# Depthwise convolution on eight 64x32 TensorE tiles, with 512-channel input sets and 21 residual places

## What was changed

The convolution's input layout changes: a set is now 16 rows of all 512 channels (4 MB, four transfers), with channel pairs dealt round four input tiles k, and partitions 64r to 64r+63 holding the pairs of output tile r. A tap becomes eight matmuls of 64 rows x 32 columns, which write quarter k of the partitions of bank r. Three ring buffers of 4 MB replace five of 2 MB. GpSimd adds no taps. VectorE adds three taps to each set of image 0, none to the own image's sets but the last two (two taps and the product). ScalarE sums all inputs of the own image from the ring and none from residuals. Channels are brought back to natural order by a permutation matmul, and by a strided copy when rows are transposed for the upsampling. The two Gram halves share a bank. There are 21 residual places instead of 19; each residual load waits only for what lies in its place, and the 11 that do not fit are all loaded after the 14th store.

```diff
-REF_SHARE = (3, 4, 3, 4, 3, 4, 3, 3, 3, 3, 3, 3, 3, 4, 3, 4)
-OWN_SHARE = (0, 4, 0, 4, 0, 4, 4, 0, 4, 4, 4, 3, 4, 3, 3, 4)
-REF_POOL = (2, 0, 0, 0, 2, 1, 2, 1, 2, 2, 2, 1, 2, 1, 2, 1)
-OWN_POOL = (0, 0, 0, 0, 0, 0, 0, 0, 0, 0, 1, 2, 1, 2, 2, 1)
+KT = 4
+R2, Q = 2, 64
+J = Q // 2
+SHARE = (3,) * REF + (0,) * (OWN - 2) + (2, 2)
-XBUF = 5
-XIN = 2 * (XR + 1) * W
-SUMMED = 9
-SLOTS = 2 * SUMMED + 1
+XBUF = 3
+XIN = KT * (XR + 1) * W
+SLOTS = 21
+RELOAD = 14
...
-        strips = [x.rearrange("(t i c) (s r) w -> t c i s (r w)", t=TILES, i=2, r=XR) for x in (x_ref, x_own)]
+        sets = [x.rearrange("(q k i) (s h) w -> s k q i (h w)", k=KT, i=2, h=XR) for x in (x_ref, x_own)]
...
-                sp.dma_start(xin[:, g % XBUF, :, 1:XR + 1, :].rearrange("c i r w -> c i (r w)"),
-                             strips[im][t, :, :, s, :]).then_inc(x_in[g % XBUF], 16)
+                for k in range(KT):
+                    sp.dma_start(xin[g % XBUF][:, k, 2 * a + 1:2 * b + 1, :].rearrange("c r w -> c (r w)"),
+                                 sets[g // S][g % S, k, :, :, 2 * a * W:2 * b * W]) \
+                        .then_inc(x_tail[k] if a > 0 else x_in[g % XBUF][k], 16)
...
             for r in range(SLOTS):
-                if r == EARLY_SLOT:
-                    sp.wait_ge(sums_done, STEPS)
-                    sp.wait_ge(km_done, 1)
-                    sp.wait_ge(conv_ps, BOTH)
+                free_place(r)
                 load_residual(*outputs[r])
             for q in range(2 * STEPS):
                 store(*outputs[q])
-                n = q - 2 + SLOTS
-                if q >= 2 and n < 2 * STEPS:
-                    sp.wait_ge(stored[n % SLOTS], 16 * slot_dmas(*outputs[n - SLOTS]))
-                    load_residual(*outputs[n])
+                if q == RELOAD - 1:
+                    for n in range(SLOTS, 2 * STEPS):
+                        sp.wait_ge(stored[n % SLOTS], 16 * slot_dmas(*outputs[n - SLOTS]))
+                        load_residual(*outputs[n])
...
-                for i in range(2):
-                    if shared(g) and last:
-                        mm = pe.matmul(half(g, i), cst[:, C_SEL:C_SEL + G],
-                                       dve_sum(g, i),
-                                       start=False, stop=True)
-                        continue
-                    tap = pe_taps(g)[n]
-                    ky, kx = ALL_TAPS[tap]
-                    dst = half(g, i)
-                    mm = pe.matmul(dst[:, :, 1:] if kx == 0 else dst, taps[:, 2 * t + i, tap, :],
-                                   tap_input(g, i, ky, kx), start=n == 0, stop=last)
+                for k in range(KT):
+                    if n == 0:
+                        arrived(pe, u, k)
+                    for r in range(R2):
+                        dst = tile_sum(u, r, k)
+                        mm = pe.matmul(dst[:, :, 1:] if kx == 0 else dst, taps[Q * r:Q * (r + 1), k, 3 * ky + kx, :],
+                                       tap_input(u, k, ky, kx)[Q * r:Q * (r + 1)], start=n == 0, stop=last)
...
+            def sum_unit(u):
+                pe.wait_ge(tap_done, taps_before(u + 1))
+                for k in range(KT):
+                    for r in range(R2):
+                        mm = pe.matmul(conv_sum(u, r)[J * k:J * (k + 1)], cst[Q * r:Q * (r + 1), C_SEL:C_SEL + J],
+                                       summed(u, k)[Q * r:Q * (r + 1)], start=False, stop=True)
+                mm.then_inc(conv_ps, 1)
...
+            def natural_order():
+                pe.wait_ge(cmean_ready, 1)
+                perm = cst[:, C_PERM:C_PERM + P]
+                pe.matmul(ps[:, PS_SMALL, SM_NAT:SM_NAT + TILES * K], perm,
+                          sorted_member[:, :, :].rearrange("c t k -> c (t k)"), start=True, stop=True)
...
-                    own_conv(KM_TAPS)
                     dve.wait_ge(km_dve, 2 * it + 3)
...
+            def added_taps(u):
+                for pair in ((0, 1), (2, 3)):
+                    if u >= REF:
+                        for k in pair:
+                            own_product(u, k)
+                    for n in range(SHARE[u]):
+                        for k in pair:
+                            added_tap(u, n, k)
...
-                if e < SUMMED:
-                    sum_residual(e)
+                if e == 0:
+                    sum_inputs(ALL - 1)
```

More of the change, by code:

```diff
@@ L64 @@
 WARM_GATES = 3, 3, 3
-C_ID, C_U, C_COEF = 0, 128, 256
+C_SEL = 0
+C_WD = C_SEL + J
+C_BN = C_WD + 9 * KT
+C_WC = C_BN + 4 * 2 * TILES
+C_WU = C_WC + N * N
+C_FIRST = C_WU + 2 * TILES
+C_ID = C_FIRST
+C_U = C_ID + P
+C_COEF = C_U + W
 C_SEED = C_COEF + H
@@ L80 @@
 C_A1 = C_A0 + P
-C_ALL = C_A1 + P
+C_PERM = C_A1 + P
+C_ALL = C_PERM + P
+SMALL = 480
 UP = (2 * HC) / (HC - 0.5)
[L87 to L91, removed]
+PS_UP, PS_GRAM, PS_T, PS_SMALL = 0, 4, 5, 7
+PS_WIDE, PS_FEAT, PS_MORE = 4, 5, 4
+GR_COUNT = 2 * P
+SM_MEAN, SM_SUM, SM_START, SM_BLK, SM_GATE, SM_NAT = 0, 8, 16, 32, 96, 112
 MO_ODDS, MO_NK, MO_X, MO_IN, MO_OUT = 0, 64, 72, 80, 88
@@ L183, in build @@
         gdiag = early(P)
+        klt, keq = (early(K * K).rearrange("p (k m) -> p k m", k=K) for _ in range(2))
         spread = early(3 * TILES * P).rearrange("p (v t c) -> p v t c", v=3, t=TILES)
         gsum = early(TILES * TILES * P).rearrange("p (a c) -> p a c", a=TILES)
+        ring_at[2] = low_end[0]
+        early(XIN)
+        late_tables = low_end[0]
+        taps = early(KT * 9 * J).rearrange("p (k n g) -> p k n g", k=KT, g=J)
+        acc = early(2 * KT * CN).rearrange("p (a k n) -> p a k n", a=2, k=KT)
+        xp = early(2 * TILES * CN).rearrange("p (a t n) -> p a t n", a=2, t=TILES)
+        ring_at[0] = low_end[0]
+        early(XIN)
+        xin = [ring(at) for at in ring_at]
         junk = xp[:, :, :, :].rearrange("p a t n -> p (a t n)")
-        assert above[0] >= 0
-        EARLY_SLOT = above[0] // SLOT
+        assert low_end[0] == (SLOTS - 1) * SLOT
         interp = sb("interp", [P, XR, W])
@@ L293, in build @@
         weights_in = sem("weights_in")
-        taps_ready = [sem(f"taps_ready{t}") for t in range(TILES)]
+        taps_ready = sem("taps_ready")
         pads_ready = sem("pads_ready")
@@ L297, in build @@
         bn_root = sem("bn_root")
-        x_in = [sem(f"x_in{r}") for r in range(XBUF)]
+        x_in = [[sem(f"x_in{r}_{k}") for k in range(KT)] for r in range(XBUF)]
+        x_tail = [sem(f"x_tail{k}") for k in range(KT)]
         halo = sem("halo")
@@ L417, in conv_strip, with shared_before @@
[L417 to L436, removed]
+        def shared_before(u):
+            return sum(SHARE[v] > 0 for v in range(u))
@@ new lines, in taps_before, with tap_number, chunks_of, pixels @@
+        def taps_before(u):
+            return KT * sum(SHARE[:u])
+        def tap_number(u, n, k):
+            return taps_before(u) + 2 * SHARE[u] * (k // 2) + 2 * n + k % 2 + 1
+        def chunks_of(u):
+            g, a, b = PIECES[u]
+            return range(CHUNKS // S * g + a * WC // P, CHUNKS // S * g + b * WC // P)
+        def pixels(u):
+            return (PIECES[u][2] - PIECES[u][1]) * WC
+        def conv_strip(u, t):
+            g, a, b = PIECES[u]
+            at = (g - S) * CN
+            return conv[:, t, at + a * WC:at + b * WC]
@@ new lines, in conv_sum, with summed, tap_input, arrived @@
+        def conv_sum(u, t):
+            return ps[:, 2 * (u % 2) + t, 0:pixels(u)]
+        def summed(u, k):
+            return acc[:, u % 2, k, 0:pixels(u)]
+        def tap_input(u, k, ky, kx):
+            g, a, b = PIECES[u]
+            r = slice(2 * a + ky, 2 * b + ky - 1, 2)
+            return xin[g % XBUF][:, k, r, 1:W - 2:2] if kx == 0 else xin[g % XBUF][:, k, r, kx - 1:W:2]
+        def arrived(eng, u, k):
+            g, a, b = PIECES[u]
+            if a > 0:
+                eng.wait_ge(x_tail[k], 16 * sum(PIECES[v][1] > 0 for v in range(u + 1)))
+            else:
+                eng.wait_ge(x_in[g % XBUF][k], 16 * (g // XBUF + 1))
@@ L495, in _, with free_place @@
+            sp.dma_start(cst[:, 0:C_FIRST], consts[:, 0:C_FIRST]).then_inc(tables_in, 16)
+            for u in range(ALL):
+                load_piece(u)
+                if u == 1:
+                    sp.dma_start(cst[:, C_FIRST:], consts[:, C_FIRST:]).then_inc(setup_in, 16)
             for tile, src in ((wg[:, :, :], w_guide), (wgx[:, :, :], w_guide_x), (wf[:, :, :], w_fuse)):
                 sp.dma_start(tile, src).then_inc(weights_in, 16)
+            def free_place(r):
+                first, end = r * SLOT, (r + 1) * SLOT
+                if first <= ring_at[1] < end:
+                    sp.wait_ge(conv_ps, LAST_OF[SETS - 3] + 1)
+                    sp.wait_ge(sums_done, LAST_OF[SETS - 3] - REF + 1)
+                    sp.wait_ge(halo, SETS - 2)
+                if first <= ring_at[1] + XIN < end:
+                    sp.wait_ge(km_done, 1)
+                if first <= ring_at[2] < end:
```

(174 more changed lines are left out.)

509 lines of the change are left out of this document (167 added, 342 removed).

## The program it belongs to

```python
# layer 0, per image b
x = depthwise_conv(sx, w_down, stride 2, 3x3, pad 1, groups=256)  # 2 inputs per group -> (b, 256, 64, 64)
xs = minmax_normalise(x[0].reshape(256, 4096))                    # image 0 alone
labels = kmeans(xs, K=8, iters=10)                                # channels are the points
slabel = rank of each cluster by the std of its mean map
v5 = mean of x over the channels of each cluster                  # (b, 8, 64, 64)
mu, var = gmm_fit(v5 over pixels, N=2, iters=10)                  # per image and cluster
gate = sigmoid(sum(mu ordered by var * w_conv))[:, slabel]
up = repeat(gate * x + x, 2, channels) * w_up
x1 = bilinear_up_x2(up) + sx
# layer 1
y = relu6(w_guide @ mean(x1 over pixels)); y = w_fuse @ y
out = x1 + relu6((y - bn_mean) * rsqrt(bn_var + eps) * gamma + beta)
```

## The kernel as it stood

| what | value |
|---|---|
| runs | 490.17, 512.95, 488.37 us (median 490.17) |
| profiled execution, its span | 489.1 us (slowest core; the others 479.0 to 484.8) |
| granted TensorE clock, mean of the two dies | 0.928, 0.923 of full |
| busy | PE 76%, DVE 65%, ACT 56%, POOL 24% |
| bytes moved | 135.85 MB, 277 GB/s over the span |
| share of the chain that ended last | PE 37%, DMA 30%, DVE 9%, ACT 7% |
| L811 (tap matmuls), L804 (adding the summed taps) | 528 and 112 matmuls |
| L572 (GpSimd adds), L646 and L626 (ScalarE products) | 74.9 us; 41.7 and 33.0 us busy |

### Profiler output for the unedited kernel

The page is one execution under the profiler, slowest core; times in us unless marked ns, Lnnn a source line. Parts: engine busy times, 40 slices in busy tenths (PEclk is TensorE's granted clock), DMA queues, the critical chain, the costliest instruction groups (busy, mean ns, idle before and its releaser), DMA issues.

```text
span 489.1 us, 6038 instructions; the slowest of 8 cores (479.0 to 489.1 us)
## 1 busy us (share of the span) xinstructions
PE 371.3 (76%) x1906; PEld 227.7 (47%) x1906; DVE 316.1 (65%) x846; ACT 273.1 (56%) x400; POOL 118.6 (24%) x119
## 2 busy tenths in 40 slices
PE   0767999989889999998989999999777777740000
PEld 0212544434534545332238888888666665630000
DVE  2667988878678888988755554346777777752000
ACT  4444688776448273477815666332777778851000
POOL 0403368666000000017860000000333333300000
PEclk9978999999989999999999999787999999995555
DMA  7999999999936372999729999301899999999995
GB/s 194 316 335 322 339 330 341 321 340 325 345 141 224 122 281 98 311 317 337 269 100 300 336 345 341 129 0 49 318 324 314 316 318 328 346 350 353 350 372 212
DMA packets 20543, 135.85 MB, mean 278 GB/s; under 512 B 2464, under 2 KB 3744, under 8 KB 5152
## 3 DMA queue, kind: packets, MB, share of 16 engines
q1 hardware_dynamic: 20512, 135.47, 81.6%
HBM read 101.91 MB, written 33.55 MB: 277 GB/s over the span
## 4 chain that ended last, share of the span: by engine, by line
PE 37%; DMA 30%; DVE 9%; ACT 7%; SPq 4%; issue 3%; ACTq 2%; POOL 0%; DVEq 0%; POOLq 0%
DMA out<-slots 15%; PE ps L811 10%; PE ps L860 8%; DMA slots<-x_own 6%; DMA bnp<-bn 5%; DMA slots<-x_ref 4%; PE ps L932 3%; PE ps L964 3%; SPq L492 2%; DVE ps L1162 2%; PE ps L891 2%; PE ps L1059 2%; PE ps L905 2%; DVE slots L1162 2%; PE ps L804 2%
## 5 line engine op out<-in xcount | busy, mean ns | idle before, releaser
L811 PE MATMUL ps<-slots 128*64 128x504 f32 (+1 forms) x528 | 138.3, 651 | 18.3 <-DMA slots<-x_ref 14.3
L1162 DVE SCALAR_TENSOR_TENSOR ps<-slots,wd,ps 128x512 f32<-128x512 f32 x116 | 78.7, 750 | 33.5 <-ACT ps L626 32.4
L1502 DVE SCALAR_TENSOR_TENSOR slots<-ps,scale,slots 128x1024 f32<-128x1024 f32 x62 | 76.8, 1279 | 25.1 <-PE ps L1059 18.9
L572 POOL TENSOR_TENSOR slots<-slots 128x504 f32<-128x504 f32 (+1 forms) x60 | 74.9, 1278 | 47.0 <-ACT slots L646 31.6
L1059 PE MATMUL ps<-interp,pairs 128*128 128x256 f32 x256 | 61.4, 393 | 25.0 <-DVE slots L1502 25.0
L811 PEld LDWEIGHTS ps<-slots 128*64 128x64 f32 x528 | 37.2, 141 | 89.7 <-issue 85.9
L748 ACT ACTIVATE slots<-slots,shift 128x2048 f32<-128x2048 f32 x31 | 62.1, 2003 | 16.5 <-DVE slots L1502 10.8
L1059 PEld LDWEIGHTS ps<-interp,pairs 128*128 128x128 f32 x256 | 48.9, 196 | 34.3 <-issue 27.9
L588 POOL TENSOR_TENSOR interp<-cst 128x1024 f32<-128x1024 f32 x16 | 30.0, 1897 | 141.9 <-PE ps L1059 141.7
L626 ACT ACTIVATE ps<-slots,wd 128x512 f32<-128x512 f32 x48 | 33.0, 718 | 34.6 <-DMA slots<-x_ref 27.0
L860 PE MATMUL ps<-conv,cst 128*128 128x256 f32 x168 | 45.9, 420 | 0.0
(11 more groups left out here) (208 smaller groups left out, 412.2 us busy)
## 6 DMA issues: line engine op xcount, KB each, us to landing
slots<-x_ref SPq DMA_DIRECT2D x16, 2048.0 KB, 19.1
slots<-x_own SPq DMA_DIRECT2D x16, 2048.0 KB, 12.3
slots<-x_own SPq DMA_DIRECT2D x27, 1024.0 KB, 19.4
out<-slots SPq DMA_DIRECT2D x27, 1024.0 KB, 22.3
slots<-x_own SPq DMA_DIRECT2D x4, 960.0 KB, 9.4
out<-slots SPq DMA_DIRECT2D x4, 960.0 KB, 4.7
late_slot<-x_own SPq DMA_DIRECT2D x1, 1024.0 KB, 5.0
out<-late_slot SPq DMA_DIRECT2D x1, 1024.0 KB, 24.6
```

The costliest lines, as they stand in the source:

```text
L572: pool.tensor_tensor(dst, of, dst, ALU.add).then_inc(pool_tap_done, 1)
L811: mm = pe.matmul(dst[:, :, 1:] if kx == 0 else dst, taps[:, 2 * t + i, tap, :], tap_input(g, i, ky, kx), start=n == 0, stop=last)
L1162: dve.scalar_tensor_tensor(dst, tap_input(g, i, ky, kx), wd[:, 2 * t + i, k:k + 1], so_far, ALU.mult, ALU.add).then_inc(tap_done, 1)
L1502: m = dve.scalar_tensor_tensor(dst, up[:, at], scale[:, 2 * t + i:2 * t + i + 1], dst, ALU.mult, ALU.add)
```

## Measured

Change in run time: -2.7%.

| | before | after |
|---|---|---|
| median of the runs, us | 493.76 (488.37 to 512.95) | 477.46 (476.82 to 504.7) |
| ratio | | 0.9731, 95% interval 0.9668 to 0.9793 |
| profiled execution, slowest core | 489.1 us | 475.4 us |
| cores, us | 479.0 to 489.1 | 466.5 to 475.4 |
| GB/s over the span | 277 | 285 |

A ratio of 0.9731 is 13 us of 490 us saved, where 23 us were forecast. Four events of every core's trace divide the span; the columns are medians of the eight cores, and in brackets the slowest core (5 before, 1 after). The mixture starts where VectorE begins the pass that writes `rows`, and the last stage starts with the first residual add.

What follows compares the result with a forecast made beforehand. Outside the serial stages the prediction took transfers as the bound, at 331 GB/s. From 490 us it took 17 us for an earlier mixture and 6 us for resident residuals: 467 us, between 452 and 488 us.

Steps and rivals of the forecast that it cites:

- Eight tiles run together, a unit costs about 1.0 us: Convolution on TensorE: a new unit, eight matmuls for 512 channels with twice the data, takes about 1.0 us.
- the rival of 1.9 us a unit: Convolution: row halves do not run together, a unit costs 1.9 us, kernel about 565 us; chance of slower by over 2%: 0.15.
- The reference stage stays bound by transfers, k-means keeps its 4.8 us: Reference stage: 12.7 us of transfers a set stay the bound; k-means: the period stays 4.8 us.
- The last two sets land by 224 us, so the mixture begins 17 us earlier, near 234 us: End of convolution: transfers need not stop from about 199 us; some 10 us of work follow the last arrival; 17 us saved.
- The mixture keeps its length, with no residual sums in it: Mixture: its length stays about 95 us, with no residual sums in it.
- Two more residuals resident are worth 6 us: Last stage: two more resident residuals take away 2.1 MB at 314 GB/s, saving 6 us.
- the terms for tiles that do not run together: Added times: reference stage 22 us, eleven k-means steps 32 us, last four sets some 30 us; 6 us saving kept.

## Looking back

### Why the prediction was right in its direction and wrong in its size

The kernel became faster, 0.9731 of before, because the convolution ended about 10 us earlier and the last stage shrank by 10 us (median core), less 8 us that the mixture lost. 23 us were forecast. On the slowest core the convolution's end gained 13.7 us where 17 were forecast, the mixture lost 11.7 where nothing was, and the last stage gained 11.8 where 6 were. The main cause of the shortfall is thus the mixture: four sums of 1.9 us each, put into its first iteration, made it 12.0 us long instead of 7.6, and behind this wait, in which TensorE was partly idle, TensorE's clock fell to half, for 27 us on the slowest core. The clock is the larger part: with the four sums left in the first iteration and filler matmuls behind it, three cores had no half clock and took 78.0 us from the mixture's start to the first residual add, and the slowest core of the changed kernel took 92.3. With the sums spread over four iterations and the eighth one filled with TensorE work, the mixture took 74.9 to 79.9 us on all cores instead of 81.2 to 92.3. The kernel's time was then 0.9645 of before; its interval overlaps that of the changed kernel, so a gain of the whole kernel is not shown.

- "Eight tiles run together, a unit costs about 1.0 us": right. Three units took 2.87 us; the rival of 1.9 us a unit did not occur. The Trainium skill, TensorEngine Tiling (Array Packing), section Available Configurations, lists 64x32 as eight tiles, and its Key Properties say that tiles work independently; this trace agrees at 0.96 us for eight matmuls that took 0.61 to 0.66 us each in k-means.
- "The reference stage stays bound by transfers, k-means keeps its 4.8 us": right, 0.99 busy at 318 GB/s, and 4.8 us from one iteration to the next.
- "The last two sets land by 224 us, so the mixture begins 17 us earlier, near 234 us": too early by 3 us on the slowest core, which gained 13.7 us, and by 7 us in the median core, which gained 10.4. (The forecast starts the mixture at the last cluster mean, 251.7 us before; VectorE's first pass of the mixture, from which the gains are measured, comes 3.7 us later. So 234 us is 238 us for that pass, which began at 241.8 us on the slowest core and 243.2 us in the median core.) VectorE took up the last quarter at 227.1 us, as transfers ran at 289 GB/s in k-means where 331 was assumed. And the sum counted only the work behind the last arrival. TensorE had 14.3 us of cluster means to do besides its units, and was itself the chain from 196.9 to 239.9 us. Both bounds lay close together: with half the means left out (7.3 us) the mixture began only 2.0 us sooner against the end of k-means, and with half of the last four sets' bytes gone as well, 4.2 us sooner.
- "The mixture keeps its length, with no residual sums in it": this is the step that failed most. The residual sums had been two passes in each of nine iterations, hidden in the 3.9 us that ScalarE has free between the exponential and the next logarithm; their removal gave nothing, and the four passes of the last input set, which the diff puts into one iteration, had no term in the sum. They cost 4.4 us in that iteration. The eighth iteration, with the permutation matmuls added, took about 1 us more, and the half clock made most of the rest. Spreading the four passes alone brought three of eight cores to 76.2 us, against 81.2 at best with the stall. Filling the stall with TensorE work, without removing it, removed the 14 to 27 us of half clock behind it on all cores. Why the stretch was 27 us on one core and 3.4 us on five others stays open.
- "Two more residuals resident are worth 6 us": too small. The last stage became 10 us shorter. With the 21 places kept and the reloads interleaved with the stores as before it took 147.9 us, so about 5 us come from loading the 11 others in one batch, which had no price in the sum, and 4.6 us with the two more places and all else that changed in this stage. Two small slips change no verdict: 2.1 MB at 314 GB/s are 6.7 us, and the terms for tiles that do not run together add up to 568 us, not 565.

### What to carry to other kernels

Work moved into a serial loop has to be priced per iteration and not in total: 34 us of sums in nine iterations were nearly free, while 8 us in one made it 4.4 us longer and were paid again in clock. When a change halves the work of the engine on the path, add up everything else in that engine's queue before taking the next arrival as the bound. On eight cores the metric is the slowest one, so compare the events of every core: here the mixture grew by 5 to 9 us on seven cores and by 16 us on the one that became the slowest.

### What the runs showed of the hardware

- The clock fell behind idle or thin TensorE work and came back after very different times: behind the same stall it stayed at 0.5 for 3.4 us on five cores and 14, 20 and 27 us on the other three, with the same program. On the slowest core TensorE was busy by the records for 28.00 of 28 us, with small matmuls, while the clock stayed at half. The Trainium skill, TensorE: Matmul & The Clock Gate, section What's actually happening, says that the clock follows how busy the engine has been recently; the kernel with filler matmuls in the stall agrees (1.00 granted from 246 to 260 us with 13.3 us busy on core 0).
- Transfers were slower beside the own image's convolution: in the changed kernel's slowest core the 8 KB pieces took 0.41 us on average from 60 to 160 us and 0.45 us from 160 to 220 us. The rate was 328 GB/s from 110 to 135 us and 284 to 293 GB/s from 150 to 205 us, with the engines 0.98 to 1.00 busy. Before the change the pieces took 0.38 us from 120 to 220 us, with the engines 0.71 busy up to 160 us and 0.65 behind it. Whether TensorE's eight input streams, ScalarE's sums or the other cores' reads cause it was not tried.
- Stores alone ran at 352 to 354 GB/s with the engines 0.95 to 1.01 busy (440 to 475 us, either order). With loads among them it was less: with the 11 last loads issued one behind each store, the slowest core moved 334 GB/s from 380 to 440 us, 0.99 busy, and the changed kernel's 310 GB/s from 385 to 405 us, 0.97 busy. The order of the same loads and stores was worth 4 to 5 us of 148 us here; the mechanism was not traced.
